# First attention block: two heads' values stationary, and an earlier place for the positional product

**Profiler page.** How to read it: one execution, slowest core, us unless ns; L and a number is a source line. 1 busy time by engine, 2 the same in 40 slices (tenths; PEclk the granted TensorE clock), 3 DMA queues, 4 the chain that set the end, 5 groups by cost and what they waited for, 6 DMA issues and landing times. The chain is left out here.

```text
span 490.8 us, 12284 instructions
## 1 busy us (share of the span) xinstructions
PE 399.5 (81%) x3006; PEld 318.0 (65%) x3007; DVE 285.7 (58%) x1037; ACT 308.5 (63%) x1018; POOL 194.9 (40%) x378
## 2 busy tenths in 40 slices
PE   5878899999853288899999999979998750889883
PEld 4646676667542166677887887867786640778773
DVE  2345566566653345678778778777866525243342
ACT  1456576777741144788888888977887611566562
POOL 1414433433301213434644544536775335143333
PEclk9989899999975555999999999998999955699998
DMA  5567655565530793443453453301111111233231
GB/s 183 177 187 189 203 180 172 162 191 153 141 96 17 233 425 133 147 176 114 158 177 114 151 178 115 115 11 34 33 47 38 31 39 58 56 77 80 70 78 45
DMA packets 46727, 61.16 MB, mean 125 GB/s; under 512 B 23144, under 2 KB 39356, under 8 KB 45664
## 3 DMA queue, kind: packets, MB, share of 16 engines
q1 hardware_dynamic: 41392, 47.98, 31.7%
q10 hardware_dynamic: 2592, 7.08, 4.5%
q0 software_dynamic: 2704, 5.65, 3.9%
HBM read 43.70 MB, written 34.54 MB: 159 GB/s over the span
## 5 line engine op out<-in xcount | busy, mean ns | idle before, releaser
L514 ACT ACTIVATE ex<-s,less 128x64 f32<-128x64 f32 x144 | 36.3, 336 | 17.5 <-DVE less L678 16.4
L1053 ACT ACTIVATE ex<-bank,less 108x108 f32<-108x108 f32 x176 | 44.4, 359 | 0.5 <-DVE less L1321 0.5
L1416 POOL DMA_INDIRECT out<-res,to x25 | 24.0, 959 | 48.1 <-DVE res L1596 46.9
L850 POOL TENSOR_TENSOR rstd<-ve,pow_col 108x1 f32<-108x1 f32 x66 | 39.3, 595 | 5.2
L408 PE MATMUL bank<-w,patch 128*128 128x128 f32 x216 | 32.2, 306 | 8.8 <-DMA patch<-patches 6.3
L988 PE MATMUL bank<-v,pT 108*108 108x68 f32 x352 | 38.8, 265 | 0.4 <-ACT pT L1078 0.4
L1506 ACT ACTIVATE hT<-bank,first_w 128x128 f32<-128x128 f32 x100 | 28.5, 368 | 14.3 <-PE bank L1467 14.3
L988 PEld LDWEIGHTS bank<-v,pT 108*108 108x108 f32 x352 | 36.5, 181 | 1.2 <-ACT pT L1078 0.7
L408 PEld LDWEIGHTS bank<-w,patch 128*128 128x128 f32 x216 | 29.0, 214 | 9.6 <-DMA w<-weights 5.4
L672 DVE TENSOR_TENSOR s<-bank,bs 128x512 f32<-128x512 f32 x18 | 12.4, 691 | 38.4 <-DMA bs<-bd_dram 38.4
L847 POOL TENSOR_TENSOR ve<-mv,eps_ 108x1 f32<-108x1 f32 x66 | 12.9, 195 | 53.2 <-DVE mv L1202 53.2
(11 more groups left out here) (227 smaller groups left out, 1180.2 us busy)
## 6 DMA issues: line engine op xcount, KB each, us to landing
sorted_dram<-empty SPq DMA_DIRECT2D x16, 1217.4 KB, 6.0
bd_dram<-bd SPq DMA_DIRECT2D x18, 508.0 KB, 2.9
patch<-patches ACTq DMA_DIRECT2D x18, 384.0 KB, 3.3
bs<-bd_dram SPq DMA_DIRECT2D x36, 128.0 KB, 3.3
W_sb<-W SPq DMA_DIRECT2D x1, 2064.0 KB, 12.8
W_sb<-W SPq DMA_DIRECT2D x1, 2048.0 KB, 13.6
rest<-sorted_dram SPq DMA_DIRECT2D x25, 65.0 KB
nt<-sorted_dram SPq DMA_DIRECT2D x25, 64.0 KB, 1.9
```

The lines of the kernel that those rows point to most:

```text
L514: e = nc.scalar.activation(ex[t.par][:, h * IMAGES:(h + 1) * IMAGES], s1[t.par][:, h, :], ACT.Exp, bias=less[t.par][:, h:h + 1])
L850: nc.gpsimd.tensor_tensor(rstd[t.par][:, :], ve[t.par][:, :], pow_col[0:G, :], ALU.pow)\
L1053: e = nc.scalar.activation(ex[t.par][:, h, :], S[0:G, h // HALF, (h % HALF) * G:(h % HALF + 1) * G], ACT.Exp, bias=less[t.par][:, h:h + 1])
L1416: pool.indirect_dma_start(out=out, out_offset=bass.IndirectOffsetOnAxis(ap=to[t.par][:, 0:1], axis=0), in_=res[t.par][:, :], in_offset=Non ...
```

**Old kernel.**

- time, median of 3 runs: 493.16 us (492.38 to 496.9)
- the profiled execution: 492.85 us, span 490.8 us
- first block within the span: about 155 us
- PE busy, 60 to 100 us: 37.43 us of 40
- ACT busy, 60 to 100 us: 28.61 us of 40
- DVE busy, 60 to 100 us: 25.03 us of 40
- PE clock granted, 60 to 130 us: 1.00
- PE clock granted, 130 to 155 us: 0.73

**Reference program.**

```
q, k, v = split(layernorm(h) @ in_proj_w.T + in_proj_b)      # 8 heads of 16
mat_ac = einsum('bhld,bhsd->bhls', q + pos_bias_u, k)
mat_bd = rel_shift(einsum('bhld,xhnd->bhln', q + pos_bias_v, pos_emb @ pos_w.T))
attn = softmax((mat_ac + mat_bd) * hd ** -0.5)
out = einsum('bhls,bhsd->bhld', attn, v)
out = out.reshape(L, B, E) @ out_proj_w.T + out_proj_b
h = h + out
```

**Patch.** The attention product now has the values of two heads stationary (32 columns) and the probabilities moving, so its outputs stand with features on partitions, four groups of 32 partitions in one bank. Four more products with a stationary half-ones matrix write the sums of the probabilities beside them, spread over the same partitions. VectorE inverts these 128 columns and multiplies, which gives the transposed output that the projection takes; TensorE's turn and ScalarE's copy go away. The value bias, which that copy added, is multiplied once by the projection's weights and added to its bias. On TensorE the positional product moves from behind the turn of x to behind the attention product, and on ScalarE the copy of its result moves to the front of the step, ahead of the exponentials; it also waits for the scores of two tiles before.

```diff
@@ -265,7 +265,10 @@
     in_half = sb("in_half", [P, HALF])
-    vv = pair("vv", [P, 2, HEADS, HD + 1])
+    vv = pair("vv", [P, 2, HEADS, HD])
+    half_ones = sb("half_ones", [P, 2, HD])
+    bvb0 = sb("bvb0", [P, P])
+    out_bias = sb("out_bias", [P, P])
     pos_p = sb("pos_p", [P, REL])
@@ -276,8 +279,7 @@
     pT = pair("pT", [P, 4 * P])
-    rs = pair("rs", [P, HEADS])
-    on = pair("on", [P, HEADS, HD])
+    rs = pair("rs", [P, P])
     oT = pair("oT", [P, P])
@@ -292,7 +294,10 @@
     half_pow_set = sem("half_pow_set")
-    ones_set = sem("ones_set")
+    half_ones_set = sem("half_ones_set")
+    bv_spread0 = sem("bv_spread0")
+    bias_moved = sem("bias_moved")
+    bias_made = sem("bias_made")
     half_mask_set = sem("half_mask_set")
@@ -325,9 +330,7 @@
     sums_inverted = sem("sums_inverted")
-    attn_normal = sem("attn_normal")
-    oT_done = sem("oT_done")
-    oT_copied = sem("oT_copied")
+    oT_made = sem("oT_made0")
     proj_done = sem("proj_done")
@@ -343,8 +346,8 @@
         "bank01": [("content", 4, scores_added)],
-        "bank6": [("attend", 6, attn_normal), ("probs", 5, pT_copied)],
-        "bank7": [("kq", 3, qu_copied), ("x", 2, xT_copied), ("o", 6, oT_copied)],
+        "bank6": [("attend", 6, oT_made), ("probs", 5, pT_copied)],
+        "bank7": [("kq", 3, qu_copied), ("x", 2, xT_copied)],
         "bank45": [("positions", 3, bd_copied)],
@@ -402,6 +405,8 @@
                 nc.tensor.matmul(BD[:, 0, 0:REL], W("pos_w"), W("pos"), start=True, stop=True).then_inc(pos_projected, 1)
+                pe.wait_ge(bv_spread0, 1)
+                nc.tensor.matmul(BD[:, 1, 0:P], bvb0[:, :], W("out_proj"), start=True, stop=True).then_inc(bias_moved, 1)
             pe.wait_ge(patch_in[t.par], 16 * (t.half + 1))
@@ -433,15 +438,21 @@
         def attend(t):
+
             done(pe, pT_copied, t)
             done(pe, vv_made, t)
             bank_read(pe, "attend", t)
+            if isinstance(t.n, int) and t.n == 0:
+                pe.wait_ge(half_ones_set, 1)
             for s in range(2):
                 for g in range(4):
-                    mm = nc.tensor.matmul(
-                        AT["attend"][s * IMAGES:(s + 1) * IMAGES, g * 34:(g + 1) * 34],
-                        pT[t.par][:, g * P + s * IMAGES:g * P + (s + 1) * IMAGES],
-                        vv[t.par][:, s, 2 * g:2 * g + 2, :].rearrange("p h d -> p (h d)"), start=True, stop=True)
+                    nc.tensor.matmul(AT["attend"][2 * g * HD:2 * (g + 1) * HD, s * IMAGES:(s + 1) * IMAGES],
+                                     vv[t.par][:, s, 2 * g:2 * g + 2, :].rearrange("p h d -> p (h d)"),
+                                     pT[t.par][:, g * P + s * IMAGES:g * P + (s + 1) * IMAGES], start=True, stop=True)
+            for g in range(4):
+                mm = nc.tensor.matmul(AT["attend"][2 * g * HD:2 * (g + 1) * HD, P:2 * P],
+                                      half_ones[:, :, :].rearrange("p h d -> p (h d)"), pT[t.par][:, g * P:(g + 1) * P],
+                                      start=True, stop=True)
             mm.then_inc(pv_done, 1)
@@ -462,12 +473,6 @@
             mm.then_inc(v_done, 1)
-
-        def turn_o(t):
-            done(pe, attn_normal, t)
-            bank_read(pe, "o", t)
-            nc.tensor.transpose(AT["o"][:, 0:P], on[t.par][:, :, :].rearrange("p h d -> p (h d)"), W("ident"))\
-              .then_inc(oT_done, 1)
 
@@ -481,14 +486,13 @@
         def project_out(t):
-            done(pe, oT_copied, t)
+            done(pe, oT_made, t)
             bank_read(pe, "out", t)
             nc.tensor.matmul(AT["out"][:, 0:P], oT[t.par][:, :], W("out_proj"), start=True, stop=True)\
               .then_inc(proj_done, 1)
 
-        pipeline(pe, [(keys, 3), (queries, 3), (attend, 6), (embed, 1), (content, 4),
-                      (turn_x, 2), (positions, 3), (turn_o, 6), (turn_probs, 5), (values, 3),
-                      (project_out, 6)], TILES, *LOOP)
+        pipeline(pe, [(keys, 3), (queries, 3), (attend, 6), (positions, 3), (embed, 1), (content, 4),
+                      (turn_x, 2), (turn_probs, 5), (values, 3), (project_out, 6)], TILES, *LOOP)
 
@@ -504,6 +508,7 @@
             after(act, bd_out[t.par], 16 * t.half)
+            reused(act, scores_added, t)
             nc.scalar.activation(bd[t.par][:, :].rearrange("p (b n) -> p b n", b=2), BD[:, :, 0:4 * REL],
@@ -544,22 +549,14 @@
 
-        def copy_o(t):
-            done(act, oT_done, t)
-            reused(act, proj_done, t)
-
-            nc.scalar.activation(oT[t.par][:, :], AT["o"][:, 0:P], ACT.Identity, bias=col("bv0")).then_inc(oT_copied, 1)
-
-        pipeline(act, [(load_patches, 0), (copy_positions, 2), (exponentials, 5), (copy_x, 2), (keep_positions, 3),
-                       (copy_o, 6), (copy_probs, 5), (copy_keys, 2), (queries(qv, bias_v, bd_done, qv_copied), 2),
+        pipeline(act, [(load_patches, 0), (copy_positions, 2), (keep_positions, 3), (exponentials, 5), (copy_x, 2),
+                       (copy_probs, 5), (copy_keys, 2), (queries(qv, bias_v, bd_done, qv_copied), 2),
                        (queries(qu, bias_u, ac_done, qu_copied), 2)], TILES, *LOOP)
 
     @block.gpsimd
     def _(pool):
         nc.gpsimd.memset(half_pow[:, :], -0.5).then_inc(half_pow_set, 1)
         nc.gpsimd.memset(eps[:, :], EPS).then_inc(half_pow_set, 1)
-        for p in range(2):
-            nc.gpsimd.memset(vv[p][:, :, :, :], 0.0).then_inc(ones_set, 1)
         pool.wait_ge(half_pow_set, 2)
@@ -601,12 +598,8 @@
         dve.wait_ge(weights_in, 48)
-        dve.wait_ge(ones_set, 2)
-        for p in range(2):
-
-            for s in range(2):
-                nc.vector.tensor_copy(vv[p][:, s, :, HD:HD + 1].rearrange("p h o -> p (h o)"), W("half_mask"))\
-                  .then_inc(ones_set, 1)
+        nc.vector.tensor_copy(bvb0[:, :], col("bv0").broadcast_to([P, P])).then_inc(bv_spread0, 1)
+        nc.vector.tensor_copy(half_ones[:, :, :], over(W("half_mask", 0, 2), 2, HD, [P, 2, HD])).then_inc(half_ones_set, 1)
         nc.vector.tensor_tensor(in_half[:, :], W("head_mask", 0, HALF), W("head_mask", HALF, HEADS), ALU.add)\
@@ -630,6 +623,9 @@
 
+                dve.wait_ge(bias_moved, 1)
+                nc.vector.tensor_tensor(out_bias[:, :], BD[:, 1, 0:P], row("out_b"), ALU.add).then_inc(bias_made, 1)
+                dve.wait_ge(bias_made, 1)
                 dve.wait_ge(pos_projected, 2)
@@ -645,17 +641,14 @@
 
-        o = AT["attend"][:, 0:HEADS * (HD + 1)].rearrange("p (h d) -> p h d", h=HEADS)
-
         def reciprocals(t):
             done(dve, pv_done, t)
-            nc.vector.reciprocal(rs[t.par][:, :], o[:, :, HD]).then_inc(sums_inverted, 1)
+            nc.vector.reciprocal(rs[t.par][:, :], AT["attend"][:, P:2 * P]).then_inc(sums_inverted, 1)
 
         def divide(t):
             done(dve, sums_inverted, t)
-            reused(dve, oT_done, t)
-            nc.vector.tensor_tensor(on[t.par][:, :, :], o[:, :, 0:HD], over(rs[t.par][:, :], 2, HD, [P, HEADS, HD]),
-                                    ALU.mult).then_inc(attn_normal, 1)
+            reused(dve, proj_done, t)
+            nc.vector.tensor_tensor(oT[t.par][:, :], AT["attend"][:, 0:P], rs[t.par][:, :], ALU.mult).then_inc(oT_made, 1)
 
@@ -663,7 +656,7 @@
             mask = W("half_mask").unsqueeze(1).unsqueeze(3).broadcast_to(shape)
-            nc.vector.tensor_tensor(vv[t.par][:, :, :, 0:HD], v, mask, ALU.mult).then_inc(vv_made, 1)
+            nc.vector.tensor_tensor(vv[t.par][:, :, :, :], v, mask, ALU.mult).then_inc(vv_made, 1)
 
@@ -680,7 +673,7 @@
             done(dve, proj_done, t)
-            nc.vector.tensor_tensor(att[t.par][:, :], AT["out"][:, 0:P], row("out_b"), ALU.add).then_inc(att_biased, 1)
+            nc.vector.tensor_tensor(att[t.par][:, :], AT["out"][:, 0:P], out_bias[:, :], ALU.add).then_inc(att_biased, 1)
 
```

**Outcome.** The edit cost 0.52% of the run time.

The changed kernel takes 496.06 us (median of 20 runs, 492.48 to 499.1), where the kernel before takes 493.24 us beside it: ratio 1.0052, 95% interval 1.0028 to 1.0076. It is slower by half a per cent. The profiled execution took 495.62 us with a span of 493.8 us.

A forecast was written before the change was run, and what follows sets the result against it. One TensorE-ScalarE loop was taken to set the first block's step, 6.67 us before, 6.93 after. The 3 us charged for 12 steps stood against drain savings (1.2 and about 1 us) and a little filling: net about zero, 493 us, range 487 to 499.

The forecast's parts named there:

- VectorE's wait for the score transfer: First block: VectorE waits for the positional scores to arrive; claimed to shrink but lie outside the loop, so given no time.
- one loop, between TensorE and ScalarE: First block: attention product through positional product, copies, projection, keys and queries to next attention; claimed to set the step, 6.67 us.
- the score transfer starts over 1 us earlier: First block: moving the positional product and its copy forward was claimed to start the transfer of their scores over 1 us earlier.
- the step before: First block of the kernel before: 3.23 us to positional product, 1.25 to copy, 1.33 to projection, 0.86 to next attention: 6.67 us.
- the new loop: First block after: scaled queries, positional product, its copy, eight exponentials, turn of the probabilities, next attention; claimed to take 6.93 us.
- the 3 us charged for it: First block's full steps: TensorE idles ahead of the turn of the probabilities; 0.25 us in some 12 steps, 3 us.
- the four products side by side: New attention product: 2048 columns, four at once, estimated 0.7 us, just hidden under the query copies; nearly 2 us without overlap.
- filling: First block's filling steps: claimed to gain a little, with no figure given.
- drain: First block's end: last tile's copy about 1.2 us earlier, and no turn and copy behind its attention, about 1 us.

**Why the prediction was right on the engines and wrong on the loop.**

The prediction said 493 us, a net of about zero. The kernel took 496.06, half a per cent slower, within the range of 487 to 499, but with an interval (1.0028 to 1.0076 of before) that leaves out no change.

**Main cause.** The load of the next patches (384 KB, issued by ScalarE) and the write of the positional scores (508 KB, issued by SyncE) moved on top of each other. Before, the load started 1.6 to 2.0 us behind the write, which landed in 2.6 to 2.9 us; after, it starts between 1.2 us ahead and 0.4 us behind, and the write lands in 3.6 to 4.9. SyncE's in-order queue waits for that landing (28.8 us of the 60 from 60 to 120 us, before 17.8), the scores come later, and a full step takes 7.58 us in place of 6.89. No wait of TensorE in these steps is for the patches themselves, and its granted clock between 66 and 120 us is 1.00 in both kernels. With 320 of the 384 KB of each load left out for tiles 8 to 17, and every instruction in its place, the write landed in 2.8 to 3.3 us, the step took 6.89 us and the kernel 0.9974 of before; the first block's last second residual started at 153.06 us, in the changed kernel at 159.56 and before at 156.82. Issuing the load 1.1 to 1.7 us behind the write brought 2.8 to 3.0 us, 6.85 us and 0.999. On the kernel before, issuing the load 0.7 us ahead of the write made the write land in 4.0 to 5.0 us.

The Trainium skill's page "DMA: Bandwidth & Descriptors", section "Issuing engines are not separate DMA queues", says that transfers started by different engines run on the same 16 DMA engines and interleave there. The trace fits this: two issuers, and 4.03 us for a write that takes 2.73 when the load starts well behind it; that the two shared engines it does not show.

**The step that failed: that VectorE's wait for the score transfer shrinks and lies outside the loop.** The prediction named one loop, between TensorE and ScalarE, and put the transfer at nothing. The profile before has a second loop, over two steps: scores, VectorE's chain to the second residual, store, write, read back, scores of the tile two further on. It took 13.55 to 14.2 us, and two steps of TensorE 13.8. TensorE didn't wait for it, but it had next to no room: in every second step the write started 0.02 us after the end of ScalarE's copy (97.20 after 97.18), and SyncE waited for that copy only 1.2 us in all between 60 and 120 us. The later write made this loop the longer one: 15.44 us for two steps. SyncE no longer waits for the copy; the copy, moved to the front of the step, starts 0.04 us after the scores of two tiles before (at 90.40 us), where it came 5.24 us behind them (at 96.16), and the exponentials come behind it. So the lateness reaches TensorE: between 66 and 120 us it waited 2.8 us before, all for ScalarE's copy of the turned outputs; after, it waits 6.4 us for VectorE's addition of the output bias, which stands behind the scores in VectorE's order, and 2.7 for the exponentials. VectorE's own wait did not shrink: 14.0 us for the read back between 60 and 120 us before, 19.0 after.

**The second false step: that the score transfer starts over 1 us earlier.** The copy is earlier in the step, the write is not. The copy that ends at 91.42 us is written at 96.99, since SyncE's queue first waits for the write ahead of it, issues the read back, and stores a tile. An earlier producer in front of a full in-order queue moves nothing, except what the transfer meets when its turn comes.

**Mis-sized: the step before.** The prediction's 6.67 us is every second step; the others take 7.1, and the mean is 6.89. Most of the difference is a gap of about 0.3 us ahead of TensorE's weight loads for the keys, for which the profile names no wait ("issue"):

```profile
91.03 0.30 PEld L454 LDWEIGHTS bank<-xT,w 128*128 128x128 f32 x2 [0.33 <-issue]
```

One turn of the kernel's loop holds two steps; what the gap is was not shown.

**Right: the sum of the new loop.** Queries, positional product, copy, exponentials, turn of the probabilities and back were given 6.93 us. With the bytes of the loads taken away TensorE does wait for the exponentials (0.51 us in one of these steps), and copies follow each other in 6.77 to 6.86 us. But beside 6.89, and not 6.67, this costs nothing: the 3 us charged for it (0.25 us in 12 steps) do not show, and even without the collision the full steps gain almost nothing (6.89 and 6.89 between tiles 7 and 13), since TensorE's saved work turns into a wait for ScalarE.

**Luck in the number.** Between the scores of tile 7 and of tile 13 the changed kernel loses 4.1 us. The prediction had 3 us for its full steps, but for another reason; that 493 and 496 lie close is in part chance.

**Right: the four products side by side.** 0.64 us for 2048 columns, forecast 0.7. The Trainium skill's page "TensorEngine Tiling (Array Packing)", section "Theoretical Speedup", gives up to four times for a small dimension of 32. The trace agrees in kind: 0.64 us for 2048 columns in tiles of 32, where the positional product takes 1.12 us for 2032 in two tiles.

**Mis-sized: filling and drain.** The filling was called "a little" and gave 2.78 us by the scores of tile 0 (1.40 of it is lost again by tile 7). It comes with the new order: the old attention in the new order starts these scores at 24.60 us, the changed kernel at 24.42, the kernel before at 27.20. Tile 0's write is issued 1.04 us earlier, and it lands in 2.64 us where it took 4.21 before, with a patch load issued 0.04 us behind it. The drain was given 2.2 us and gave nothing: from the scores of tile 13 to the last second residual it takes 39.12 us before and 39.13 after. Behind the last tile's scores 0.57 us are saved (11.91 to 11.34), where the turn and the copy are gone. But three writes of the drain land in 3.2 to 4.2 us with no patch load beside them (before 2.85 to 3.4). With the loads of 64 KB they land in 2.8 to 3.1 us, and the drain takes 37.81 us, 1.3 less than before. What the late ones met was not taken apart.

**Not the cause: the dearer inversion.** VectorE's inversion of the sums, which the prediction gave no term, grew from about 0.2 to 0.93 us in each of 18 tiles, 13.4 us of VectorE in all. With it cut back to 8 columns, the other inverses left out, the ratio was 1.0058 (changed kernel 1.0052). It runs beside GpSimd's root, which ends at 93.21 us in the step where the inversion ends at 93.08, and the normalisation waits for both. The interval of that run (1.002 to 1.0097) leaves room for a share of the inversion of some 0.3%.

**Left open.** Why the load and the write come to this distance. With the new attention in the old order they collide in half of the steps (the kernel took 502.23 us, 1.0191 of before, part of it in one slow step of the filling); with the old attention in the new order hardly ever (491.66 us, 0.9977). It is not the same in every execution either: in the one profile with the inversion cut, the fastest of ten executions, most loads started 0.7 to 1.3 us behind the write; whether chance or the short inversion did that was not shown, nor what sets the distance. Nor was the ratio of 1.0424 of the kernel before with the load beside the write parted into its two causes, the late write and the late patches.

**What to carry to other kernels.**

When a change moves or shortens work, write down for every transfer of the loop what else is in flight when it starts, before and after; a load keeps its place in its own engine's order, and may meet another transfer there (here it went from 1.6 us behind the write to 1.2 ahead). Before a wait is put at nothing because it lies outside the loop, ask how much room it has: close its own loop, here over two steps and through the DMA queue's own waits (1.2 us in 60 for ScalarE's copy), and compare the lengths. A load that isn't urgent belongs behind the issue of the transfer that someone waits for, and the first loads, which are urgent, where they were.

**What the runs showed of the hardware.**

A write of 508 KB lands in 2.6 to 3.0 us when a load of 384 KB starts over 1.05 us behind it, in 3.1 to 3.45 us at 0.5 to 0.95 us, and in 3.6 to 5.0 us when the load starts from 1.8 us ahead to 0.35 behind (all writes from 66 us on in the seven profiles with full loads, while there are loads). By these, an estimate: 1 us of distance is worth 1 to 2 us of landing (2.70 us at 1.13 us behind and 4.69 at 0.14; 2.85 at 1.30 and 3.83 at 0.33). With a load of 64 KB between 0.75 us ahead and 0.85 behind, the write lands in 2.8 to 3.3 us. The distance to the load is not all that counts: from 38 to 54 us, where GpSimd loads weights as well, writes of the kernel before took 4.0 to 4.3 us with the load 0.75 to 1.43 us behind, and in the last tiles, where no patches are loaded, writes took from 2.6 to 4.4 us.

VectorE's inversion took 926 ns for 128 columns and 175 ns for 8, so 6.3 ns for each further column (751 ns over 120), where the multiplication of the same 128 columns takes 292 ns in all. The Trainium skill's page "VectorE: DVE Perf Modes", section "First, the fixed hardware budget", says that an inversion is an iterative division with a repeat count of 8. The repeats are shown by no run here; the trace fits them in that a column of the inversion is dearer than one of the multiplication.
